# Where the eight samples' angles, powers and key masses are computed, and who normalises x1

## The diff under test

The MLP units and the score rounds get another distribution of the same arithmetic. Pair 0's tanh and arctangent go from the score stage to the MLP stage, where all four pairs now have them. Pairs 0 and 1 get their powers right after the MLP; pairs 2 and 3 get them in rounds 2 and 4 of the next score stage (before: pair 0 in the score stage, pairs 1 to 3 after the MLP). With this the two table loads in the score stage go. The key masses and scalings are in order of pairs before round 0 and in rounds 1, 3 and 5 (before: pair 0 in the MLP, the others in rounds 0, 1 and 3). Three down projections instead of one come before round 0. The normalisation of x1 goes from DVE (round 6) to POOL (round 4), and add_bias from round 4 to round 6. moments1 comes in round 2, ahead of the clips (before: at the end of round 1), and rstd1 in round 3 instead of 2.

```diff
@@ -760,23 +760,21 @@
 
 
 
-        STEPS_AT = [[], [("logs", 0)], [("logs", 1)],
-                    [("logs", 2), ("set", SIG_ATAN), ("tanh", 0)],
-                    [("atan", 0), ("set", LN_EXP), ("logs", 3)],
-                    [("ln", 0), ("logs", 4)], [("exp", 0), ("logs", 5)], [("logs", 6)]]
-
-        ANGLES_AT = {-1: (1, "tanh"), 1: (2, "tanh"), 3: (3, "tanh"), 5: (1, "atan"), 7: (2, "atan"), 9: (3, "atan")}
-
-        POWERS = [(1, "ln"), (1, "exp"), (2, "ln"), (3, "ln"), (2, "exp"), (3, "exp")]
-        MASS_AT = {0: 1, 1: 2, 3: 3}
+        LOGS_AT = {1: 0, 2: 1, 3: 2, 4: 3, 5: 4, 6: 5, 7: 6}
+        POWERS_AT = {2: 2, 4: 3}
+
+        ANGLES_AT = {0: (0, "tanh"), 1: (1, "tanh"), 3: (2, "tanh"), 4: (3, "tanh"),
+                     6: (0, "atan"), 7: (1, "atan"), 8: (2, "atan"), 9: (3, "atan")}
+
+        POWERS = [(0, "ln"), (0, "exp"), (1, "ln"), (1, "exp")]
+        MASS_AT = {1: 1, 3: 2, 5: 3}
         RSTD2_AT = 2
         BACK_AT = 1
         K_AT = {1: (4, 5), 2: (6, 7)}
-        MASS_U_AT = {5: 0, 6: 1}
         OUT_ON_DVE = {0, 1}
         LAST_AT = 3
         V_AT = {4: 0, 5: 1, 6: 2, 7: 3}
-        DOWN_AT = {-1: (0,), 0: (1,), 1: (2,), 2: (3,), 3: (4,), 4: (5,)}
+        DOWN_AT = {-1: (0, 1, 2), 1: (3,), 2: (4,), 3: (5,)}
         JOBS = []
         for s in range(-1, G + 2):
             if 0 <= s < G:
@@ -900,21 +898,34 @@
                 pool.tensor_tensor(h_bias[:], h_bias[:], w.out_bias[:].unsqueeze(1).to_broadcast([P, NR, C]), ALU.add
                                    ).then_inc(hb_ready, 1)
 
+            def normalise1(g):
+
+                pool.wait_ge(mv1_ready, g + 1)
+                pool.wait_ge(rstd1_ready, g + 1)
+                for t in range(NR):
+                    pool.tensor_scalar(x1[:, t, :], h_in[:, t, :], mv1[:, t, 0:1], rstd1[:, t:t + 1],
+                                       ALU.subtract, ALU.mult).then_inc(x1_ready, 1)
+
             def body(it, before, now):
+                if 0 in now:
+                    scale_values(it, 0)
                 for s in range(G):
-                    if 0 in now and s in MASS_AT:
+                    if 0 in now and s == 3:
                         scale_values(it, MASS_AT[s])
-                    if 0 in now and s == 4:
-                        add_bias(it)
+                    if 2 in now and s == 4:
+                        normalise1(it + 2)
+                    if 0 in now and s == 5:
+                        scale_values(it, MASS_AT[s])
                     if 1 in now and s:
                         difference(it + 1, s - 1)
+                    if 0 in now and s == 1:
+                        scale_values(it, MASS_AT[s])
+                    if 0 in now and s == 6:
+                        add_bias(it)
                 if 1 in now:
                     difference(it + 1, G - 1)
                 for u in range(4 if 2 in now else 0):
                     q_heads(it + 2, u)
-
-                if 1 in now:
-                    scale_values(it + 1, 0)
 
             iterate(pool, body)
 
@@ -1011,19 +1022,16 @@
                 if now == {2}:
                     act.preload_act_table_set(LN_EXP)
                 for s in range(G):
-                    if 0 in now and s not in OUT_ON_DVE:
+                    if 0 in now and s not in OUT_ON_DVE and s not in POWERS_AT:
                         weighted_out(it, s)
-                    if s == 2 and 2 in now:
+                    if s == 3 and 2 in now:
                         rstd(rstd1, mv1, mv1_ready, it + 2, rstd1_ready, rstd_order(it, 1))
-                    for step, n in STEPS_AT[s] if 1 in now else ():
-                        if step == "logs":
-                            logs(it + 1, n)
-                        elif step == "set":
-                            act.preload_act_table_set(n)
-                        elif step in ("tanh", "atan"):
-                            angle(it + 1, n, step)
-                        else:
-                            power(it + 1, n, step)
+                    if 1 in now and s in LOGS_AT:
+                        logs(it + 1, LOGS_AT[s])
+                    if 0 in now and s in POWERS_AT:
+                        power(it, POWERS_AT[s], "ln")
+                        weighted_out(it, s)
+                        power(it, POWERS_AT[s], "exp")
                     if 0 in now and s > 1:
                         out_turned(it, s - 2)
                 if 1 in now:
@@ -1188,14 +1196,20 @@
             def body(it, before, now):
                 out_, score, proj = 0 in now, 1 in now, 2 in now
                 down = -1 in now
-                for t in DOWN_AT[-1] if down else ():
+                for t in (0, 1) if down else ():
                     result(it - 1, t)
+                if out_:
+                    key_mass(it, 0)
+                if down:
+                    result(it - 1, 2)
                 if proj:
                     if not out_:
                         moments1(it + 2)
                 for s in range(G):
                     if out_ and s in OUT_ON_DVE:
                         weighted_out(it, s)
+                    if proj and out_ and s == 2:
+                        moments1(it + 2)
                     if score:
                         clip(it + 1, s, 0)
                     if out_ and s:
@@ -1208,10 +1222,6 @@
                         result(it - 1, t)
                     if score and s in V_AT:
                         values(it + 1, V_AT[s])
-                    if proj and out_ and s == 1:
-                        moments1(it + 2)
-                    if proj and s == 6:
-                        normalise(x1, h_in, mv1, rstd1, mv1_ready, rstd1_ready, it + 2, x1_ready)
                 if out_:
                     head_out(it, G - 1)
                     for t in range(NR):
@@ -1231,8 +1241,6 @@
                         mlp_unit(it, u)
                     for n in K_AT.get(u, ()) if proj else ():
                         qk_unit(it + 2, n)
-                    if score and u in MASS_U_AT:
-                        key_mass_of(it + 1, 0, MASS_U_AT[u])
 
             iterate(dve, body)
```

## The program it belongs to

```python
q, k, v = split(layernorm(h) @ w_qkv.T + b_qkv)       # 16 heads of 16
cos   = einsum('bhsd,bhtd->bhst', l2norm(q), l2norm(k))
g     = arccos(clip(cos, -1 + 1e-7, 1 - 1e-7))
a     = (1 + g) ** -3.2
n_r, n_c = a.sum(-1), a.sum(-2)
kt    = a / n_r[..., :, None] / n_c[..., None, :]
probs = kt / max(kt.sum(-1, keepdims=True), 1e-12)
h = h + (probs @ v) @ w_out.T + b_out
x = layernorm(h)
h = h + (silu(x @ w_gate.T) * (x @ w_up.T)) @ w_down.T
```

## The kernel as it stood

| what | us |
|---|---|
| time, median of 3 | 1024.8 |
| profiled execution: its own time | 1024.9 |
| its span | 1022.5 |
| PE busy | 814.7 (80%) |
| ACT busy | 668.4 (65%) |
| DVE busy | 648.0 (63%) |
| POOL busy | 349.9 (34%) |
| chain that ended last, ACT / PE / DVE / POOL | 31% / 27% / 17% / 2% |
| mean of one clip (DVE L1115), two per sample | 0.828 |
| mean of one reduction of key_mass (DVE L1149), two per pair | 1.489 |
| mean of one difference (POOL L887), one per sample | 2.989 |
| mean of one scaling (POOL L880), two per pair | 0.611 |
| mean of a tanh, arctan, power ln or power exp of a pair (ACT) | 2.38 to 2.39 |

### One profiled run, no edit

How to read it: one execution, slowest core, us unless ns; L and a number is a source line. 1 busy time by engine, 2 the same in 40 slices (tenths; PEclk the granted TensorE clock), 3 DMA queues, 4 the chain that set the end, 5 groups by cost and what they waited for, 6 DMA issues and landing times.

```text
span 1022.5 us, 17258 instructions
## 1 busy us (share of the span) xinstructions
PE 814.7 (80%) x6962; PEld 657.5 (64%) x6962; DVE 648.0 (63%) x1464; ACT 668.4 (65%) x753; POOL 349.9 (34%) x256
## 2 busy tenths in 40 slices
PE   4979552666378988898899888888988898787797
PEld 3844221555266966786678677766966786586696
DVE  0565643463576687678767777776687677665552
ACT  0212120499996799689778977896799688767210
POOL 3032331256165037205620642265037204700100
PEclk9989765777579999999999999999999998998989
DMA  9730001101001000200100010001000000100000
GB/s 298 280 107 0 1 10 34 62 1 31 1 2 36 28 1 28 63 1 4 56 32 1 28 32 32 2 28 38 26 2 27 32 1 2 46 13 1 28 1 26
DMA packets 23309, 36.84 MB, mean 36 GB/s; under 512 B 1424, under 2 KB 20496, under 8 KB 23104
## 3 DMA queue, kind: packets, MB, share of 16 engines
q1 hardware_dynamic: 21344, 29.40, 8.5%
q0 software_dynamic: 1888, 6.36, 2.0%
HBM read 30.05 MB, written 10.75 MB: 40 GB/s over the span
## 4 chain that ended last, share of the span: by engine, by line
ACT 31%; PE 27%; DVE 17%; issue 4%; POOL 2%; DVEq 1%; DMA 0%; SPq 0%; ACTq 0%
PE ps L1335 11%; ACT scores L990 7%; ACT scores L993 5%; PE ps L1299 5%; DVE key_mass L1149 5%; ACT scores L944 4%; ACT ln_one_plus_cos L943 4%; ACT scores L974 3%; PE ps L1348 3%; PE ps L1390 2%; ACT scores L977 2%; POOL scores L887 2%; DVE stats L1063 2%; ACT L1022 2%; PE ps L1284 1%
## 5 line engine op out<-in xcount | busy, mean ns | idle before, releaser
L887 POOL TENSOR_TENSOR scores<-ln_one_plus_cos,scores 82x1312 f32<-82x1312 f32 x64 | 190.6, 2989 | 58.3 <-ACT scores L944 58.3
L1348 PE MATMUL ps<-w_down,hidden 128*128 128x256 f32 x576 | 148.4, 412 | 22.8 <-DVE h L1140 22.5
L880 POOL TENSOR_TENSOR v_weighted<-v_weighted 82x256 f32<-82x256 f32 x64 | 39.1, 611 | 330.8 <-DVE v_weighted L1152 330.8
L1348 PEld LDWEIGHTS ps<-w_down,hidden 128*128 128x128 f32 x576 | 114.8, 206 | 44.8 <-DVE h L1140 25.0
L1115 DVE TENSOR_SCALAR scores<-ps 82x656 f32<-82x656 f32 x128 | 104.8, 828 | 28.1 <-PE ps L1270 28.1
L1149 DVE TENSOR_REDUCE key_mass<-scores 82x16 f32<-82x1312 f32 x64 | 95.3, 1489 | 21.4 <-ACT scores L993 21.4
L1335 PE MATMUL ps<-x2T,w_gate_up 128*128 128x328 f32 x384 | 93.3, 324 | 7.2 <-DVE sigmoid L1131 4.0
L1335 PE MATMUL ps<-x2T_lo,w_gate_up 128*128 128x328 f32 x384 | 90.7, 318 | 5.8 <-DVE x2T_lo L1093 5.8
L1335 PE MATMUL ps<-x2T,w_gate_up_lo 128*128 128x328 f32 x384 | 90.3, 316 | 0.0
L984 ACT ACTIVATE sigmoid<-ps 128x328 f32<-128x328 f32 x96 | 42.1, 439 | 72.3 <-PE ps L1335 72.0
L1131 DVE TENSOR_TENSOR sigmoid<-ps,sigmoid 128x328 f32<-128x328 f32 x96 | 47.1, 491 | 65.8 <-ACT sigmoid L984 65.8
(11 more groups left out here) (189 smaller groups left out, 1689.0 us busy)
## 6 DMA issues: line engine op xcount, KB each, us to landing
h_in<-tokens SPq DMA_DIRECT2D x8, 640.0 KB, 4.4
h_bias<-tokens SPq DMA_DIRECT2D x8, 640.0 KB, 4.4
out<-h SPq DMA_DIRECT2D x8, 640.0 KB, 3.3
tokens<-in_txt SPq DMA_DIRECT2D x1, 4928.0 KB, 36.7
patches<-in_patches SPq DMA_DIRECT2D x1, 2304.0 KB, 23.7
patches<-in_patches SPq DMA_DIRECT2D x1, 1536.0 KB, 17.0
h_in<-tokens SPq DMA_DIRECT2D x8, 128.0 KB, 4.3
h_bias<-tokens SPq DMA_DIRECT2D x8, 128.0 KB, 4.3
```

Of the source, the lines that this page charges most:

```text
L887: pool.tensor_tensor(sc[0:S, s, :], lnp[0:S, s % 2, :], sc[0:S, s, :], ALU.subtract).then_inc(x_ready, 1)
L1348: last = pe.matmul(bank(b, C), hid[:, k, ROWS[t]:ROWS[t] + P], w.d[:, k, :], start=(k == 0), stop=(k == HK - 1))
```

## A guess before measuring

ACT bounded the kernel before; the change ties the rounds to the masses in a ring. Seven iterations at 5 us each (+35), less 8 to 12 in the first score stage, gave about +24: 1049 us, range 1008 to 1068.

## On the chip

New time over old: 1.099, so slower.

The changed kernel takes 1127.4 us (median of 4 runs, 1125.4 to 1135.2), against 1027.2 us for the kernel before in the same comparison: a ratio of 1.099, with a 95% interval of 1.093 to 1.104. It is slower by a tenth. The profiled execution has a span of 1125.1 us.

The account below looks back on a forecast made before the run.

Parts of the forecast that it names:

- the ring: Score rounds, DVE, POOL and PE: clip, mass (3.5 us), scaling, weighting, scores, clip tie the rounds to the key masses.
- The MLP ends 1.3 us later: MLP stage on ACT: pair 0's tanh and arctangent, 2 x 2.39 us, move in; its end estimated 1.3 us later.
- The first logarithm comes a little earlier: Start of the score stage's logarithms on ACT: first one near 562.5 us, against 563.1 before.
- the ring as a sum of the means of its operations: Score rounds: summing mean operation lengths round the ring puts clip 5 at about 591.3 us, against 589.6 before.
- From the clips of sample 5 to the end of the last logarithm: POOL waits for mass 3 before difference 4 (3.5 + 0.6 + 3.0 + 3.0 us); last logarithms end near 604, against 599.3.
- ACT would end some 4 us earlier: Score stage: from the first logarithm on, without new waits, ACT would end some 4 us earlier than before.
- The bias delays the residuals: add_bias (3.47 us), behind difference 5 on POOL, ends near 605 us, where residual 0 began at 597.2.
- The first score stage gains 8 to 12 us: First score stage, without output: some 12 us less on ACT, of which 8 to 12 were counted as gain.
- The strongest other side named: Ring costs less than summed latencies, ACT stays the limit: 4 us per iteration and 8 more back, 990 us.

## Review

### Why the prediction was right about the direction and wrong about the size

Forecast were 1049 us (range 1008 to 1068) and a slower kernel; measured were 1127.4 us, a ratio of 1.099. The direction was right, and so was the ring as a mechanism; what it costs was put too low. The main cause is the place of the key masses: taken in rounds 1, 3 and 5 behind that round's clips, they close a ring over DVE (clip, mass), POOL (scaling) and PE (weighting, then scores in order behind it). Making that one change alone in the kernel before took it from 1023.7 to 1129.4 us, a part of it (5.3 us of 16.8 per iteration) by a slower normalisation; putting the masses a round earlier in the changed kernel brought it to 1085.7 us. The costs of the parts of the change do not add up: the places of the masses alone cost 106 us in the kernel before, but taking the ring away in the changed kernel gives back only some 40 of its 100 us, as other limits then come forward (told below).

Point by point, for one steady iteration unless said otherwise:

- "The MLP ends 1.3 us later": 1.2 us (22.4 to 23.6). Right.
- "The first logarithm comes a little earlier", forecast 13.3 us after the end of the MLP: 14.4 us in this iteration and 13.6 to 13.8 us in the others. The 0.7 us between them are PE's first weighting and scores, which came after a wait and ran at the lower clock.
- **The step that failed most: the ring as a sum of the means of its operations.** The prediction took the clips of sample 5 to end 42.1 us after the MLP, with PE's operations at the length that they have in the kernel before, at the full clock; they ended after 45.9 us, and the last logarithm after 62.5 us instead of 54.8. PE waited for the scaling ahead of samples 0, 2, 4 and 6, and behind three of the four waits it ran at about half the clock. In the chain up to the last logarithm this costs 0.7 us at sample 0, 1.1 us at the scores of sample 1 and the turning, 1.8 and 1.0 us at sample 4 and the value projection behind it, and 1.8 and 0.7 us at those of sample 6: about 7 us, an estimate from the rows of this trace, of the 7.7 us by which the last logarithm came too late. The ring's cost, put at 5 us per iteration, is 12.5. No run held the clock up through the waits, so what it would give back was not measured. One run bears on it: with x1 normalised on DVE in round 3, an operation of 1.9 us stood in the ring in addition, but behind the wait ahead of sample 2 PE then ran at the full clock in four of five iterations, and the kernel took 1124.4 us, no longer than the changed one.
- From the clips of sample 5 to the end of the last logarithm, forecast 12.7 us: 16.6 us, of which 2.5 us are the clock at sample 6. The prediction let only POOL's differences wait for mass 3. But the weighting of sample 6 waits for the same mass, and its scores, the weighting and scores of sample 7 and ACT's copy of the weighted output stand behind it. ACT waited 5.7 us for the weighting, and the last logarithm began as soon as the clips of sample 7 were done.
- "ACT would end some 4 us earlier" without new waits: the prediction's own terms give 3.2 us, 0.6 us from the earlier first logarithm and 2.6 us from the two table loads.
- "The bias delays the residuals": it does not. The bias ended at 652.2 us and the first residual began at 652.8, directly behind the last head's output on DVE.
- "The first score stage gains 8 to 12 us": nothing was gained. In that stage ACT waited 7.1 us for a difference behind POOL's normalisation, which the sum had left out (7.2 us against 2.1 on DVE), and the logarithms ended at 235.1 us against 235.6. By the first sigmoid of group 0, behind the first score stage with outputs, the kernel was 18.2 us behind: 6.2 us of this at the first logarithm of that stage, 11.8 us in its rounds.
- The last group, whose powers now stand in rounds without scores, was taken as neutral: it lost another 8.7 us. Together: 18.2 + 76.7 for the six iterations between + 8.7, less 1.0 in the last MLP, is 102.6 us, the difference of the spans.

The strongest other side named, that ACT stays the limit and the kernel gets to 990 us, did not come even when the rings were taken away: with all powers after the MLP and the masses in their old rounds the changed kernel still took 1088.1 us. So without the rings 61 of the 100 us are still lost, to other parts of the change. An iteration of that kernel is 10.0 us longer than before: 1.2 us in the MLP, 4.9 us for ACT's longer way to the first logarithm, 2.0 us in the rounds and 1.8 us behind them. In the rounds ACT has 12.1 us of work less than before (four operations of 2.39 us and two table loads), but it waits, 7.1 us of it for a difference that stands on POOL behind the normalisation of x1. What that kernel would take with x1 normalised on DVE in a round where POOL rests was not run, nor were the two saved table loads, 2.6 us per iteration, tried alone.

### What to carry to other kernels

When work is put between two steps of a pipeline, follow the order of every engine around once: where a producer (here the mass on DVE) stands behind this round's output of another chain (the clip), and the next round of both chains stands behind the producer on a third engine (PE), each round costs the sum of all latencies, though no engine is busy for more than 76% of the span. Price an engine that waits in such a ring at the length its operations have behind a wait (here 1.32 us for 32 small matmuls) and not at that of running work (0.77 us). Walk the ring to the end of its last lap and include every instruction that merely stands in order behind the waiting one. Taking other work out of such a round can be worth more than it looks: an in-order engine does not fill its wait with what stands behind it, and adds that work to the lap (here 52 us for the down projections).

### What the runs showed of the hardware

DVE's tensor_scalar from SBUF to SBUF, 128x256 float32, takes 0.40 us with POOL idle. Begun while a tensor_tensor of POOL ran, it took up to 4.3 us, and it ended 0.15 to 0.16 us after the end of a POOL operation in all 36 cases over 0.5 us (in the kernel before, in the same with late masses, and with x1 on DVE in round 6 and in round 3). None that began beside a running operation of POOL ended before it. These rows read as an operation that is held until POOL is done, and held on where POOL's next operation follows at once, not as one that runs slowly. Six of them took 8.3 us in one kernel and 7.4 us in another, while POOL's operations kept their 3.0 us. In the kernel before they began 0.4 us ahead of the end of a POOL operation in the steady part, and took 2.1 us. The Trainium skill, GPSIMD Engine Reference, section Specifications, says that POOL's SBUF interfaces are shared with VectorE and that there is contention with DVE instructions in a 2-port mode or with two SBUF inputs; the runs agree in that the same operation was long beside a busy POOL and short beside an idle one. DVE's clips from PSUM, beside the same POOL operations, kept their 0.83 us.

The same operation on POOL takes 1.21 us, three times DVE's 0.40. The Trainium skill, GPSIMD Engine Reference, section Engine selection, calls one-input operations on GPSIMD roughly line-rate; for this one, with its two per-partition operands, the measurement decides, and moving it costs 5.1 us for six.
